# Opening weights in 128 KB arrays, first keys and fold by halves, one operation for mask and maximum, position rows of 256 words

## What was changed

Wk, Wq and Wv of stage A leave the packed array for an array of their own, `opening`, of six contiguous pieces of 128 KB. The queue's order behind them is new: rows, then stage C's keys and values, then the depth gate, unit 0; unit 3 and `wq` come ahead of the spline's weights. `keys_a` and `fold_a` signal their first half on its own, and `fold_a` and `a_scores` wait for each half of their input. The folded keys are negated, the mask becomes 0 or 1e30, and one operation adds it and takes the row's minimum. The rows of the distances are 256 words apart in place of 255. The factor of a tile no longer waits for the scaled query bias. The lists of steps of all engines are new; the matmuls, unread ones among them, are as many as before.

```diff
-MASKED = -1.0e10 * A_SCALE
+MASKED = 1.0e30
+RP = 256
+OPENING_FILL = 6
 ORDER = {
     "PE": """
-        first_idle keys_a fold_a values_a a_turn/0 a_turn/1 a_scores/0 a_scores/1 a_probs/0 a_probs/1 a_values/0
-        a_values/1 keys_c b_turn/0 values_c b_gate/0 up:0/0 up:1/0 b_turn/1 down:0/0 up:0/1 b_columns/0 up:1/1
+        first_idle keys_a fold_a a_turn/0 a_scores/0 a_turn/1 values_a a_probs/0 a_scores/1
+        a_values/0 keys_c a_probs/1 values_c b_turn/0 a_values/1 b_gate/0 up:0/0 up:1/0 down:0/0 b_columns/0 b_turn/1
...
-        c_values:3/0 c_scores:0/1 c_result/0 c_scores:1/1 kan_idle:0/0 c_scores:2/1 c_probs:0/1 kan_idle:1/0
-        kan_turn/0 c_scores:3/1 c_probs:1/1 c_residual/1 c_values:0/1 c_values:1/1 c_probs:2/1 kan_base/0 c_probs:3/1
-        c_values:2/1 c_values:3/1 kan_mm:0/0 kan_mm_lower:0/0 c_result/1 kan_mm:1/0 kan_mm_lower:1/0 kan_idle:0/1
-        kan_turn/1 kan_idle:1/1 d_turn/0 kan_base/1 d_values_gate/0 d_query:0/0 d_keys/0 d_query:1/0 kan_mm:0/1
-        d_one_hot/0 kan_mm_lower:0/1 kan_mm:1/1 kan_mm_lower:1/1 d_picked/0 d_rel:0/0 d_rel:1/0 d_turn/1
-        d_values_gate/1 d_query:0/1 d_keys/1 d_query:1/1 d_scores/0 d_columns/0 d_columns/1 d_one_hot/1
-        scores_idle:0/0 d_picked/1 d_probs:0/0 d_probs:1/0 d_rel:0/1 d_rel:1/1 d_values:0/0 d_values:1/0
-        scores_idle:0/1 heads_idle:0/0 d_scores/1 d_heads:0/0 d_heads:1/0 d_sum:0/0 d_sum:1/0 d_probs:0/1 d_probs:1/1
+        c_query/1 c_values:2/0 c_values:3/0 c_result/0 c_scores:0/1 c_scores:1/1 c_probs:0/1 kan_turn/0 c_scores:2/1
+        c_probs:1/1 c_scores:3/1 c_residual/1 c_values:0/1 c_values:1/1 c_probs:2/1 kan_base/0 c_probs:3/1
+        c_values:2/1 c_values:3/1 kan_mm:0/0 c_result/1 kan_mm_lower:0/0 kan_mm:1/0 kan_mm_lower:1/0 kan_turn/1
+        kan_idle:0/0 kan_idle:0/1 kan_idle:1/0 d_turn/0 kan_base/1 d_values_gate/0 d_keys/0 d_query:0/0 d_query:1/0
+        kan_mm:0/1 kan_mm_lower:0/1 kan_mm:1/1 kan_mm_lower:1/1 d_one_hot/0 d_picked/0 kan_idle:1/1 d_turn/1
+        d_rel:0/0 d_rel:1/0 d_values_gate/1 d_query:0/1 d_keys/1 d_query:1/1 d_one_hot/1 d_scores/0 scores_idle:0/0
+        d_columns/0 d_picked/1 d_probs:0/0 d_probs:1/0 d_values:0/0 d_rel:0/1 d_rel:1/1 d_values:1/0 d_columns/1
+        d_scores/1 heads_idle:0/0 d_heads:0/0 d_heads:1/0 d_sum:0/0 d_sum:1/0 d_probs:0/1 scores_idle:0/1 d_probs:1/1
...
-            load_packed(0, wk0_in[0])
-            load_packed(1, wk0_in[1])
-            load_packed(2, wq0_in)
-            load_packed(3, wv0_in)
-            load_packed(4, small_in)
+            for k, arrived in enumerate((wk0_in, wq0_in)):
+                for c in range(C):
+                    sp.dma_start(FIRST[:, k, c, :], opening[k, c]).then_inc(arrived[c], 16)
+            for c in range(C):
+                sp.dma_start(FIRST[:, 2, c, :], opening[2, c]).then_inc(wv0_in, 16)
             sp.dma_start(ROW[:, :], rows.partition_broadcast(P)).then_inc(rows_in, 16)
+            load_packed("wk", c_keys_in)
+            load_packed("depth_gate", small_in)
             load_unit(0)
-            load_packed(5, c_keys_in)
...
             load_unit(1)
             load_unit(2)
+            load_unit(3)
+            load_packed("wq", wq_in)
             sp.dma_start(scaler[:, :, :], spline_s.rearrange("p (c o) -> p c o", c=C)).then_inc(spline_in[0], 16)
...
-            load_unit(3)
-            load_packed(6, wq_in)
...
-                    first = band.offset + j * GROUP * RANKS * RW + lo - g * GROUP + RW // 2
-                    shifted = bass.AP(band.tensor, first, [[RANKS * RW - 1, GROUP], [RW, RANKS], [1, hi - lo]])
+                    first = band.offset + j * GROUP * RANKS * RP + lo - g * GROUP + RW // 2
+                    shifted = bass.AP(band.tensor, first, [[RANKS * RP - 1, GROUP], [RP, RANKS], [1, hi - lo]])
...
                         last = mm(PS[0][:, a, 0:256], wk0[:, c, a * P:(a + 1) * P], CT[:, c, :], c == 0, c == C - 1)
-                last.then_inc(k0_mm.sem, 1)
+                        if c == C - 1:
+                            last.then_inc(k0_mm.sem if a else keys_part, 1)
 
             def fold_a():
-                pe.wait_ge(wq0_in, 16)
-                pe.wait_ge(*k0_low.both(1))
-                pe.wait_ge(*k0_high.both(1))
-                columns_of(lambda a: PS[1][:, a, 0:256], wq0, K0).then_inc(g0_mm.sem, 1)
+                for c in range(C):
+                    pe.wait_ge(wq0_in[c], 16)
+                    pe.wait_ge(*(k0_high if c else k0_low).both(1))
+                    for a in range(C):
+                        last = mm(PS[1][:, a, 0:256], wq0[:, c, a * P:(a + 1) * P], K0[:, c, :], c == 0, c == C - 1)
+                        if c == C - 1:
+                            last.then_inc(g0_mm.sem if a else fold_part, 1)
...
             def a_mask(t):
                 dve.wait_ge(mask_loaded, 16)
-                keep(t, v.tensor_scalar(NM[t][:, :], MASK[:, t, :], 0.0, BIG, ALU.not_equal, ALU.mult))
-                settle(t)
-                keep(t, v.tensor_scalar(NM[t][:, :], NM[t][:, :], MASKED, None, ALU.add))
+                keep(t, v.tensor_scalar(NM[t][:, :], MASK[:, t, :], 0.0, MASKED, ALU.is_equal, ALU.mult))
...
                 dve.wait_ge(*sa_mm.at(t, 1))
-                keep(t, v.tensor_tensor(PA[t], PS[t][:, 3, 0:256], NM[t][:, :], ALU.min))
-                settle(t)
-                v.tensor_reduce(nmax[t][:, 0:1], PA[t], AX_X, ALU.max, negate=True).then_inc(nmax_a.sem, 1)
+                v.tensor_tensor_reduce(PA[t], PS[t][:, 3, 0:256], NM[t][:, :], 1.0, BIG, ALU.add, ALU.min,
+                                       nmax[t][:, 0:1]).then_inc(nmax_a.sem, 1)
```

More of the change, by code:

```diff
@@ L82 @@
     ("q_w", C * EA * HD), ("k_w", C * HD), ("v_w", C * KV), ("o_w", EA * 256), ("rel", RW), ("fgate", C * EF))
-CUTS = [0, 256] + [PACK[name][0] for name in ("wq0", "wv0", "depth_gate", "wk", "wq", "base")] + [NPACK]
+PARTS = ("depth_gate", "wk", "wq", "base")
+CUTS = dict(zip(PARTS, zip([PACK[name][0] for name in PARTS], [PACK[name][0] for name in PARTS[1:]] + [NPACK])))
 ROWS, NROWS = places(("dp_b1", P), ("dp_w2", P), ("bv", 256), ("v_b", KV), ("gate_b", E0), ("dp_b2", 1), ("g", 4))
@@ L110 @@
-        f_up:1/1 f_columns/1 f_down:3/0 f_up:2/1 f_bias/1 f_down:0/1 f_down:1/1 f_down:4/0 f_down:2/1 f_down:3/1
-        f_down:5/0 f_down:4/1 f_up:3/1 f_down:5/1 f_down:6/0 f_down:6/1 f_down:7/1 f_down:7/0 f_down:8/0 f_down:8/1
+        first_idle keys_a fold_a a_turn/0 a_scores/0 a_turn/1 values_a a_probs/0 a_scores/1
+        a_values/0 keys_c a_probs/1 values_c b_turn/0 a_values/1 b_gate/0 up:0/0 up:1/0 down:0/0 b_columns/0 b_turn/1
+        up:2/0 b_gate/1 b_bias/0 up:3/0 down:1/0 down:2/0 down:3/0 up:0/1 up:1/1 c_turn/0 down:0/1 c_query/0
@@ new lines @@
+        b_columns/1 up:2/1 c_scores:0/0 c_scores:1/0 up:3/1 b_bias/1 c_probs:0/0 c_scores:2/0 down:1/1 down:2/1
+        down:3/1 c_probs:1/0 c_scores:3/0 c_residual/0 c_probs:2/0 c_values:0/0 c_values:1/0 c_turn/1 c_probs:3/0
+        c_query/1 c_values:2/0 c_values:3/0 c_result/0 c_scores:0/1 c_scores:1/1 c_probs:0/1 kan_turn/0 c_scores:2/1
+        c_probs:1/1 c_scores:3/1 c_residual/1 c_values:0/1 c_values:1/1 c_probs:2/1 kan_base/0 c_probs:3/1
+        c_values:2/1 c_values:3/1 kan_mm:0/0 c_result/1 kan_mm_lower:0/0 kan_mm:1/0 kan_mm_lower:1/0 kan_turn/1
@@ L112 @@
+        d_values:0/1 heads_idle:0/1 f_turn/0 d_values:1/1 f_gate/0 f_up:0/0 d_heads:0/1 f_up:1/0 d_heads:1/1
+        d_sum:0/1 d_sum:1/1 f_columns/0 f_up:2/0 f_bias/0 f_down:0/0 f_up:3/0 f_turn/1 f_down:1/0 f_gate/1 f_up:0/1
+        f_up:1/1 f_columns/1 f_down:2/0 f_down:3/0 f_bias/1 f_up:2/1 f_down:0/1 f_down:1/1 f_down:4/0 f_down:2/1
+        f_down:3/1 f_down:5/0 f_down:4/1 f_up:3/1 f_down:5/1 f_down:6/0 f_down:6/1 f_down:7/1 f_down:7/0 f_down:8/0
+        f_down:8/1
     """,
     "DVE": """
-        keys_a a_stats/0 a_stats/1 a_norm/0 fold_a a_norm/1 a_mask/1 a_mask/0 a_scores/0 a_scores/1 a_factor/0
@@ L115 @@
[L115 to L124, removed]
@@ L130 @@
-        f_bias/1 f_down:0/1 f_down:1/1 f_down:2/1 f_down:3/1 f_down:4/0 f_down:5/0 f_down:4/1 f_down:5/1 f_down:6/0
-        f_down:6/1 f_down:7/0 f_down:7/1 f_down:8/1 f_down:8/0
+        a_stats/0 keys_a a_norm/0 a_stats/1 fold_a a_norm/1 a_mask/1 a_mask/0 a_scores/0 iota a_scores/1 a_factor/0
+        a_values/0 b_stats/0 a_factor/1 b_norm/0 values_c a_values/1 b_gate/0 b_stats/1 b_depth/0 b_best/0 b_spread/0
+        b_norm/1 b_columns/0 down:0/0 b_bias/0 b_gate/1 down:1/0 down:2/0 down:3/0 c_stats/0 b_best/1 c_norm/0
@@ new lines @@
+        b_depth/1 b_spread/1 spline_less:0 spline_upper:0 spline_less:1 spline_upper:1 c_scores:0/0 c_scores:1/0
+        b_columns/1 spline_lower:0 down:0/1 spline_lower:1 b_bias/1 c_scores:2/0 spline_less:2 spline_less:3 down:1/1
+        down:2/1 c_probs:0/0 down:3/1 c_stats/1 c_scores:3/0 c_norm/1 c_probs:2/0 spline_upper:2 spline_lower:2
+        spline_lower:3 kan_sum/0 c_scores:0/1 kan_stats/0 c_scores:1/1 kan_norm/0 c_probs:0/1 kan_turn/0 c_scores:2/1
```

(91 more changed lines are left out.)

20 lines of the change are left out of this document (1 added, 19 removed).

## The computation

```python
def A(h1, h2, mask, Wq, Wk, Wv):               # one head of width 256
    Q, K, V = h1 @ Wq.T, h2 @ Wk.T, h2 @ Wv.T
    E = where(mask == 0, -1e10, Q @ K.T)
    return softmax(E / 16) @ V
# x + tanh(g) * A(layernorm(x), ctx)
# B: mixture of 4 experts (256 -> 512 -> 256) with a depth per token
# C: attention with 8 heads on ctx, then a spline layer (KAN)
def D(x):                                      # 2 of 8 heads per token
    scores = einsum('bqeh,bkh->beqk', q, k)
    rel_s = einsum('bqeh,rh->beqr', q, rel_table)       # 129 distances
    rel_idx = clip(pos[None, :] - pos[:, None], -64, 64) + 64
    scores = scores + take_along_axis(rel_s, rel_idx[None, None], axis=-1)
    ...
# F: mixture of 16 experts (256 -> 128 -> 256), 2 per token
```

## The kernel as it stood

| | before |
|---|---|
| median of 3 runs | 173.63 us |
| lowest and highest | 166.07 and 186.7 us |
| profiled execution | 167.61 us |
| its span (core 5, the slowest; all 162.8 to 165.9) | 165.9 us |
| PE / DVE / ACT busy, share of the span | 92% / 64% / 39% |
| moved by DMA | 17.68 MB |
| chain that ended last: PE, DMA, DVE, ACT | 72%, 10%, 7%, 5% |

### One profiled run, no edit

The page is one execution under the profiler, slowest core; times in us unless marked ns, Lnnn a source line. Parts: engine busy times, 40 slices in busy tenths (PEclk is TensorE's granted clock), DMA queues, the critical chain, the costliest instruction groups (busy, mean ns, idle before and its releaser), DMA issues.

```text
span 165.9 us, 2645 instructions; the slowest of 8 cores (162.8 to 165.9 us)
## 1 busy us (share of the span) xinstructions
PE 153.3 (92%) x890; PEld 125.3 (76%) x890; DVE 105.7 (64%) x326; ACT 65.0 (39%) x205; POOL 12.2 (7%) x24
## 2 busy tenths in 40 slices
PE   6896999999999989999989987959999999999992
PEld 6564799999997765658864874638868989998980
DVE  0166564618637785899779986832744836855884
ACT  3006196432045654893076002135434530184020
POOL 8120110000200010100110002000001001000000
PEclk9999999999999999999999999995999999999999
DMA  5899999999366994000000001010010000000001
GB/s 126 198 298 291 260 313 345 309 369 303 147 201 154 255 231 174 0 0 4 2 0 0 0 0 63 4 39 36 29 39 0 6 0 0 0 4 0 0 0 63
DMA packets 5988, 17.68 MB, mean 107 GB/s; under 512 B 692, under 2 KB 2648, under 8 KB 5592
## 3 DMA queue, kind: packets, MB, share of 16 engines
q1 hardware_dynamic: 5256, 16.74, 34.3%
q10 hardware_dynamic: 720, 0.79, 1.5%
HBM read 16.74 MB, written 0.78 MB: 106 GB/s over the span
## 4 chain that ended last, share of the span: by engine, by line
PE 72%; DMA 10%; DVE 7%; ACT 5%; issue 2%; POOL 1%; SPq 1%; DVEq 0%; ACTq 0%
PE psum L511 66%; DMA packed_weights<-in_packed 5%; DMA rel_rows<-room_late_tile 3%; DMA room_late_tile<-rel_rows 2%; PE psum L536 2%; ACT room_probs_tile L954 1%; POOL rstd_tile L490 1%; PE psum L666 1%; PE psum L784 1%; DVE bn_stats_tile L1084 1%; ACT room_late_tile L987 1%; DVE neg_max_tile L1260 1%; DVE normed_rows_tile L1095 1%; SPq L419 1%; ACT probs_columns_tile L962 1%
## 5 line engine op out<-in xcount | busy, mean ns | idle before, releaser
L511 PE MATMUL psum<-normed_columns_tile,w_slot 128*128 128x128 f32 x256 | 30.6, 276 | 0.0
L511 PEld LDWEIGHTS psum<-normed_columns_tile,w_slot 128*128 128x128 f32 x256 | 30.1, 192 | 0.4
L511 PE MATMUL psum<-w_slot,hidden_columns_tile 128*128 128x256 f32 x128 | 29.9, 381 | 0.1
L511 PEld LDWEIGHTS psum<-w_slot,hidden_columns_tile 128*128 128x128 f32 x128 | 23.5, 190 | 3.8 <-issue 1.1
L932 ACT ACTIVATE hidden_columns_tile<-psum,packed_weights 128x128 f32<-128x128 f32 x64 | 18.0, 372 | 17.0 <-PE psum L511 17.0
L1430 DVE SCALAR_TENSOR_TENSOR residual_rows_tile<-psum,gates_tile,residual_rows_tile 128x256 f32<-128x256 f32 x30 | 14.0, 482 | 2.8 <-PE psum L511 2.2
L490 POOL TENSOR_TENSOR rstd_tile<-rstd_tile,minus_half 128x1 f32<-128x1 f32 (+1 forms) x12 | 7.4, 616 | 112.9 <-DVE rstd_tile L1091 112.9
L511 PE MATMUL psum<-spline_weights,room_late_tile 128*128 128x256 f32 x64 | 14.6, 382 | 0.0
L511 PEld LDWEIGHTS psum<-spline_weights,room_late_tile 128*128 128x128 f32 x64 | 11.8, 190 | 2.3 <-issue 0.8
L511 PE MATMUL psum<-packed_weights,normed_columns_tile 128*128 128x512 f32 (+3 forms) x40 | 10.8, 398 | 0.6 <-ACT normed_columns_tile L878 0.6
L511 PE MATMUL psum<-packed_weights,room_late_tile 128*128 128x256 f32 (+1 forms) x40 | 10.3, 406 | 0.5 <-ACT room_late_tile L1015 0.5
(11 more groups left out here) (175 smaller groups left out, 226.8 us busy)
## 6 DMA issues: line engine op xcount, KB each, us to landing
w_slot<-in_units SPq DMA_DIRECT2D x16, 512.0 KB, 9.6
packed_weights<-in_packed SPq DMA_DIRECT2D x1, 2711.5 KB, 26.2
spline_weights<-in_spline_w SPq DMA_DIRECT2D x2, 1024.0 KB, 20.8
packed_weights<-in_packed SPq DMA_DIRECT2D x3, 256.0 KB, 8.0
packed_weights<-in_packed SPq DMA_DIRECT2D x1, 512.0 KB, 11.7
rel_rows<-room_late_tile SPq DMA_DIRECT2D x2, 255.0 KB, 4.6
bias_rows<-in_rows SPq DMA_DIRECT2D x1, 328.5 KB, 10.5
ctx_columns<-in_ctx_t ACTq DMA_DIRECT2D x2, 128.0 KB, 3.8
```

Of the source, the lines that this page charges most:

```text
L511: return pe.matmul(o, a, b, start=start, stop=stop)
```

## Forecast, written ahead of the run

TensorE, busy 92% of the span, was taken to bound the kernel; about 1.1 us from the opening and 1 us from the attention with relative positions would take 167.6 us to about 165.5 us, range 161 to 171.

## Timing with the edit

Change in run time: -1.5%.

| | before | after |
|---|---|---|
| median (lowest to highest), 4 runs each | 169.85 us (165.65 to 186.7) | 163.45 us (162.83 to 163.54) |
| ratio, 95% interval | | 0.9846 (0.98 to 0.9893) |
| profiled execution / its span | 167.61 / 165.9 us | 163.49 / 161.8 us |
| span of the median core | 164.05 us | 161.4 us |

The medians in us, here and in the experiments, contain disturbed executions, which every ratio leaves out. The change makes the kernel 1.5% faster here, and 2.4% when measured again on another chip (experiment 7).

The account below looks back on a forecast made before the run.

Parts of the forecast that it names:

- That TensorE bounds the kernel and only its waits and its clock can be won: Whole kernel: TensorE is busy 92% of the span, so time falls only where it idles or runs at lower clock.
- The sum: Whole kernel: the profiled execution of 167.6 us would become about 165.5 us, 1.3% less.
- the second term: Attention with relative positions, 100 to 126 us: evener rows and the new order gain 1 us, of 3.3 us idle.
- The opening: 0 to 17 us: copying keys by halves, earlier weights and one VectorE operation saved gain about 1.1 us of 3.8 idle.
- The halves: Opening: ScalarE copies the first half of the keys while PE makes the second; with earlier weights, 0.6 us.
- The saved VectorE operation: Opening: each tile's mask and maximum, two operations of 0.42 us in series, become one; 0.5 us.
- The position rows: Attention with relative positions, 100 to 126 us: rows of 1,024 bytes instead of 1,020, with the new order, 1 us.
- Evener rows may shorten the write: Attention with relative positions: 1,024-byte rows move the same bytes but may shorten the 5.21 us write; part of 1 us.
- The new order hides more of it: Attention with relative positions: the new order hides more of the position rows' write; part of the 1 us.
- the loads behind the opening are reordered but keep their sum; I give that nothing: Loads behind the opening: reordering gains nothing, as their sum stays and PE is full between 17 and 45 us.
- The unread products only stand elsewhere: Unread products: as many as before, only moved; no time was given to this.
- The feared loss: Unit 0 behind 512 KB more, reordered steps open a PE gap: 1.8 us clock, as much idle; slower by over 2% 0.15.

Follow-up runs that it names:

- experiment 7: The kernel after, unchanged, run again on another chip against the kernel before: 163.11 us (163.02 to 163.51), ratio 0.9764 (0.9636 to 0.9892).

## Afterwards

### Why the prediction was right, and where it was not

**The main cause.** The new start of stage A (loads of 128 KB, keys and fold by halves, one operation for mask and minimum) and the rows of 256 words gain the time, and the new steps of the engines are what lets the start gain and the rows gain more. With the old start alone put back the kernel took 166.88 us, ratio to before 0.9996 (0.9948 to 1.0043); with rows of 255 words alone put back 167.21 us, ratio 0.9986 (0.9918 to 1.0053). The new order of loads and steps by itself made the kernel slower, 1.0077 (1.0005 to 1.0149). Only all together came to 0.9846. The stages show it, by PE's idle time in us, median of the eight cores of one execution each:

| kernel | 0 to 22 us | 22 to 50 | 50 to 98 | 98 to 126 | ratio |
|---|---|---|---|---|---|
| before | 3.9 | 0.0 | 1.7 | 3.4 | 1 |
| new rows alone | 3.8 | 0.0 | 1.7 | 2.5 | 0.991 |
| new loads' order and new steps alone | 4.7 | 0.2 | 3.1 | 2.5 | 1.0077 |
| all new but the steps | 3.9 | 2.3 | 1.7 | 2.5 | 1.0144 |
| all new but the start | 4.8 | 0.2 | 3.1 | 1.2 | 0.9996 |
| all new but the rows | 2.4 | 0.2 | 3.6 | 2.3 | 0.9986 |
| after | 2.6 | 0.2 | 3.6 | 1.0 | 0.9846 |

In the opening, the new start with the old steps gains nothing (3.9 us) and the new steps with the old start lose 0.9 us; together they gain 1.3. In the attention with relative positions, rows alone and steps alone gain about 1 us each, and together 2.4. The new steps pay 1.9 us for it between 50 and 98 us. No run paired the new start with the old order of both loads and steps, so its share without any of the new order is read from the stage alone.

**That TensorE bounds the kernel and only its waits and its clock can be won** held. The median core has 12.5 us of PE idle time before and 10.9 after, with as many matmuls, and 1.6 us less busy time, which nothing in the prediction foresaw. It goes with the new steps (150.3 us busy with the new order of loads and steps alone, 151.7 us with all new but the steps); why the same 890 matmuls then take less stays open.

**The sum.** The prediction took 1.3% off the profiled execution (167.6 to 165.5 us); the measured ratio is 0.9846, and 0.9764 (0.9636 to 0.9892) when both kernels were measured again on another chip. In microseconds the kernel came out lower, at 163.45, because that one execution of 167.6 lay above the best of before, 165.65. That the percentage came so near is partly luck: the second term, 1 us, was less than half of the 2.4 us that its stage gained, and 1.9 us more idle time between 50 and 98 us, which the prediction put at nothing, took much of that back. The 1.6 us less busy time were not foreseen either.

**The opening, forecast at 1.1 us.** Tile 0's result came 1.6 us earlier, and PE's idle time to 17 us fell by 1.4 us on the slowest core. The halves, forecast together with earlier weights at 0.6 us, look worth about 1 us: with whole signals the kernel took 164.22 us (163.22 to 165.26) beside 163.11 us (163.02 to 163.51), two ranges that overlap. What the prediction did not see is where this comes from. The new step list puts the statistics of x ahead of VectorE's copy of the keys, so without halves the fold waits for x; and with the new loads x itself lands earlier (6.0 to 8.1 us on the eight cores, against 7.6 to 9.3 us with the old loads in the new order). With the whole start undone PE waited 3.1 us on the slowest core, and the granted clock was 0.64 in the five microseconds from 12 us on. The saved VectorE operation was not measured by itself.

**The position rows, forecast at 1 us with the new order.** This term was too small: PE's idle time from 98 to 126 us fell from 3.4 to 1.0 us in the median core, and the one core of eight whose clock averaged 0.93 there disappeared. "Evener rows may shorten the write" was right, and the write fell by a third to more than a half, from 3.5 to 5.2 us to about 2.2 us. The rows alone, in the old order, gave a ratio of 0.991 (0.9859 to 0.9962), 1.5 us. "The new order hides more of it" was right too: with rows of 255 words it left 2.3 to 2.5 us of that idle time in place of 3.4. It is the place where each token's piece begins that counts: 2,040 bytes written at every 2,048 landed in 2.1 to 2.5 us.

**The step that failed: "the loads behind the opening are reordered but keep their sum; I give that nothing".** Nothing was near the net number, for the wrong reason: between 22 and 50 us the kernel after has 0.2 us of PE idle time, but only because loads and steps were reordered together. With the old steps on the new queue VectorE waited 5.0 us for spline weights and the ratio was 1.0144; with the new steps on the old queue PE waited 3.7 us for an expert's weights and, with the old start, it was 1.0265. In both the slowest core's granted clock fell to 0.50 in the four microseconds that followed, half level, 1.2 GHz. The sum of bytes said nothing of this.

**"The unread products only stand elsewhere"** missed 2.2 us of PE idle time between 62 and 80 us (0.4 to 2.6 us), where two steps of four such products, 1.03 us each, had filled waits. The clock stayed at 1.00, and the lead at 98 us was still 1.8 us; what their move cost was not measured by itself.

**The feared loss** (a new gap on PE and a second fall of the clock, 170 us) did not come in the change as made, but it is what the two kernels with only one of the two orders new showed: 169.32 us with the new queue and the old steps, 170.88 us with the new steps and the old queue and start. On the clock, the Trainium skill, TensorE: Matmul & The Clock Gate, Part 1, says that the gate passes half the pulses after idling and full rate after activity; the traces agree, with 0.50 behind those waits on the slowest core of each and 1.00 again from 44 us on, with PE busy throughout.

### What to carry to other kernels

Treat the order in one DMA queue and the static step lists of the engines as one object: for each step that reads a late load, compare the landing with the first use, and look at what stands behind it on an engine that takes its steps in order. Where rows go through device memory on the critical path, try a round pitch for each partition's piece (here 2,048 bytes in place of 2,040) before looking for ways to hide the write. In a metric of the slowest of eight cores, a wait that sometimes exceeds its filling costs more than its mean, because the slowest core counts and the core that it hits can lose its clock as well.

### What the hardware showed that was not expected

- A write of 255 KB in pieces of 2,040 bytes set end to end took 3.5 to 5.2 us (median per core) in the kernel before, 2.6 to 3.8 us in the kernel after with such rows, 2.9 to 4.2 us with the old start as well, and 2.1 to 2.5 us as soon as the pieces began 2,048 bytes apart. Why the first three differ stays open.
- With the 768 KB of first weights in six contiguous loads of 128 KB on one queue, x on another queue landed earlier: VectorE first read it at 6.9 to 7.4 us in the median core of the five kernels with these loads and the new steps, against 7.8 to 8.5 us in the three with the old loads and the new steps. Whether the size of the loads or their being contiguous does it was not tried.
- The length of a PE wait did not decide alone whether the clock fell. In one execution of the kernel before, a wait of 1.67 us on core 5 was followed by a granted clock of 0.50, and one of 1.55 us at the same place on core 4 by 1.00; with the old steps and all else new, a wait of 2.5 us on core 4 was followed by 0.59 in the next two microseconds and one of 2.9 us on core 7 by 1.00. Before, core 5 and then core 4:

```profile
111.55 1.18 PE L765 MATMUL psum<-ident,room_late_tile 128*128 128x128 f32 x4 [1.67 <-ACT room_late_tile L1024]
...
112.00:115.00 3.00, 2.96 (x10) 2.61 (x11) 1.09 (x4) 1.31 (x5) 0.03 (x1) 0.50 0.00 0
```

```profile
111.46 0.93 PE L765 MATMUL psum<-ident,room_late_tile 128*128 128x128 f32 x4 [1.55 <-ACT room_late_tile L1024]
...
112.00:115.00 3.00, 3.00 (x19) 2.73 (x20) 1.03 (x4) 2.41 (x10) 0.40 (x1) 1.00 0.13 44
```
